# Context mix of a Perceiver cross-attention: high and low context in one 512-column matmul, the halves added on VectorE

## The chip, the cores and the metric

One core of one Trainium2 chip. The metric is the device time of one execution in microseconds; the number to compare with is the median of three runs of the kernel before, 1806.74 us.

## What is computed

The reference is one Perceiver block in float32: cross-attention, self-attention, and an FFN with emulated fp8 weights, each with a residual. Only the cross-attention is touched. Its core, cut to what matters:

```python
q_big = jnp.einsum('bshk,hkq->bshq', q_hk, w_kc_q)
kv_rope = kv_c * cos[None] + _rotate_half(kv_c) * sin[None]
q_r = jnp.einsum('bshq,hqr->bhsr', q_big, W_qr)
k_r = jnp.einsum('bld,hdr->bhlr', kv_rope, W_kr)
scores = jnp.einsum('bhsr,bhlr->bhsl', q_r, k_r)
attn = jax.nn.softmax(scores, axis=-1)
ctx_c = jnp.einsum('bhsl,bld->bhsd', attn, kv_rope)
```

There are 4 batch rows, 16 heads, 128 queries and 2048 context rows of 256 numbers. The last line is the context mix.

## The kernel before, in words

`cross_attention` (L463) works through 64 steps, one for each batch row b and head h; step n is b*16 + h. All matrix products that need float32 accuracy are split: a number is a high part that TensorE takes in one pass and a low part that is the rest, and `product` (L63) makes three matmuls of it: high by high (L66), high by low (L67), low by high (L68).

The work of one head is spread over two steps, so that TensorE always has something. In step n, TensorE's program (`step`, L652) is, in this order:

- scores of head n: four chunks of 512 context rows into four PSUM banks, six 512-column matmuls each (`score_chunk`, L629). Between them stand the transposes of the last two chunks of the probabilities of head n-1 (`turn_chunk`, L618; four 128x128 transposes a chunk, each chunk waiting for exp on ScalarE and for a free bank);
- the mix of head n-1 (`mix`, L638): for each of 16 tiles t of 128 context rows one `product` with the turned probabilities as weights (`pt_hi`, `pt_lo`) and the context `kn` as the moving operand, into the first 256 columns of `o_bank`. `kn[:, t, :]` holds the high half of the context in its first 256 columns and the low half in the other 256. The last matmul of each quarter counts up `summed`;
- the transposes of the first two chunks of head n (8 transposes);
- `turn_out` of head n-1 (L645): wait for `mixed`, then two 128x128 transposes of it.

ScalarE (`step`, L736) moves turned probabilities out of PSUM as the high half (`hi_chunk`, L710), takes exp of the scores (L757), normalises the mix by `normalised` (L715: waits for the last `summed`, reads `o_bank`, multiplies by 1/total, writes `mixed`), makes the high half of chunks 0 and 1 of head n, and copies the turned result back (`result`, L721).

VectorE (`step`, L820) takes the chunk maxima (L812), the low half of the turned probabilities (`lo_chunk`, L814), the total and its reciprocal (L846, L848), and pieces of a task of another stage, the FFN weights: in rows b = 0 and 1 the largest magnitude of two weight tiles a step (L868), in rows 2 and 3 the rounding of one tile (L879, L882, L894). `tile_first` stands ahead of the total, `tile_second` behind the reciprocal, and then come `lo_chunk(n, 0)` and `lo_chunk(n, 1)`.

All engines run their programs in order; the order is written out by hand. Steps are of five kinds. "inside" steps are 56 and run in loops of two, so that every second one ends with a loop jump. Three "row_end" steps (n = 15, 31, 47) also turn the next row's context (`turn_context`, L608) between the quarters of the mix. Three "row_start" steps (n = 16, 32, 48) also round the next row's context to its high half: ScalarE and VectorE take two quarters each (`rows_hi`, L706 and L806), as soon as the mix has read them; GpSimd then makes the low half (`split`, L588) and after that rotates the row after it (`Rope.rotate`). The first step is "start", the last is "end" and drains the last head. SP's queue loads the context of row b+2 when `split` is done, and the weight tiles behind it in the same queue.

Of the kernel before, what the change touches and what calls it, by code (L numbers as in the profile page):

```python
# [22 lines left out]
ALU = mybir.AluOpType  # L23
ACT = mybir.ActivationFunctionType
AX_X = mybir.AxisListType.X

P = 128
B, S, D = 4, 128, 1024
T = B * S
L, DC = 2048, 256  # L30
# [5 lines left out]
LT = L // P  # L36
# [27 lines left out]
def product(pe, out, w_hi, w_lo, m_hi, m_lo, first, last):  # L64

    pe.matmul(out, w_hi, m_hi, start=first, stop=False)  # L66
    pe.matmul(out, w_hi, m_lo, start=False, stop=False)  # L67
    return pe.matmul(out, w_lo, m_hi, start=False, stop=last)  # L68
# [394 lines left out]
def cross_attention(nc, mem, rope, q_abs, ctx_dram, ffn_dram, w_max, w_scale, w_inv, ffn8_dram, latents):  # L463
# [3 lines left out]
    with ExitStack() as own:  # L467
        def sb(name, shape, dt=F32):
            return own.enter_context(nc.sbuf_tensor(f"xa_{name}", shape, dt))
# [5 lines left out]
        kn = sb("kn", [P, LT, 2 * DC], F32R)  # L475
# [2 lines left out]
        qs_hi, qs_lo = two("qs_hi", [P, CT, S], F32R), two("qs_lo", [P, CT, S], F32R)  # L478
        cmax, neg_max = sb("cmax", [P, LQ]), two("neg_max", [P, 1])
        csum, total, inv = two("csum", [P, LQ]), sb("total", [P, 1]), two("inv", [P, 1])  # L480
        mixed = sb("mixed", [P, DC])
        w_tile = two("w_tile", [P, D])
        warm = sb("warm", [P, 2])
        scaled, lift, rounded = sb("scaled", [P, D]), sb("lift", [P, D]), sb("rounded", [P, D], BF16)
# [8 lines left out]
        exp_done, total_ready, inv_ready = [mem.sem(f"xa_{n}") for n in ("exp_done", "total", "inv")]  # L493
        turned, pt_hi_ready, pt_lo_ready = mem.sem("xa_turned"), mem.sem("xa_pt_hi"), mem.sem("xa_pt_lo")
        summed, mixed_ready = mem.sem("xa_summed"), mem.sem("xa_mixed")
        out_turned, out_ready = mem.sem("xa_out_turned"), mem.sem("xa_out_ready")
        w_in = [mem.sem(f"xa_w_in{u}") for u in range(2)]
        w_seen, warm_ready = mem.sem("xa_w_seen"), mem.sem("xa_warm")
# [42 lines left out]
        with nc.Block() as block:  # L541
# [65 lines left out]
            def _(pe):  # L607
# [30 lines left out]
                def mix(n, q):  # L638

                    for t in range(q * QT, (q + 1) * QT):  # L640
                        mm = product(pe, o_bank[:, 0:DC], pt_hi[:, t, :], pt_lo[:, t, :], kn[:, t, 0:DC],
                                     kn[:, t, DC:2 * DC], t == 0, t == LT - 1)
                    mm.then_inc(summed, 1)

                def turn_out(n):  # L645
# [50 lines left out]
            def _(act):  # L696
# [18 lines left out]
                def normalised(n, v):  # L715
                    act.wait_ge(summed, LQ * n + LQ)
                    act.wait_ge(inv_ready, n + 1)
                    act.activation(mixed[:, :], o_bank[:, 0:DC], ACT.Copy, scale=inv[v][:, 0:1])\
                       .then_inc(mixed_ready, 1)

                def result(n, b, h):  # L721
                    act.wait_ge(out_turned, n + 1)
# [70 lines left out]
            @block.vector  # L793
            def _(dve):
                def query(n, b, h, u):
                    dve.wait_ge(qs_hi_ready, n + 1)
                    dve.tensor_tensor(qs_lo[u][:, :, :], query_rows(b, h), qs_hi[u][:, :, :].bitcast(F32),
                                      ALU.subtract).then_inc(qs_lo_ready, 1)

                def context_lo(b, c, banks):  # L800
                    dve.wait_ge(kt_hi_ready, 2 * LQ * b + c + 1)
                    d, rows = chunk(c)
                    dve.tensor_tensor(kt_lo[:, d, rows], banks[c % len(banks)][:, :], kt_hi[:, d, rows].bitcast(F32),  # L803
                                      ALU.subtract).then_inc(kt_lo_ready, 1)

                def rows_hi(q):  # L806
                    rows = slice(q * QT, (q + 1) * QT)
                    dve.tensor_copy(kn[:, rows, 0:DC], rope.kv[:, rows, :]).then_inc(kn_hi_ready[1], 1)

                def max_chunk(n, c):  # L810
                    dve.wait_ge(scored, LQ * n + c + 1)
                    dve.tensor_reduce(cmax[:, c:c + 1], s_bank[c][:, :], AX_X, ALU.max).then_inc(chunk_max, 1)  # L812

                def lo_chunk(n, c):  # L814
                    dve.wait_ge(pt_hi_ready, LQ * n + c + 1)
                    rows = slice(c * QT, (c + 1) * QT)
                    dve.tensor_tensor(pt_lo[:, rows, :], t_bank[c % 2][:, :].rearrange("p (t s) -> p t s", s=S),  # L817
                                      pt_hi[:, rows, :].bitcast(F32), ALU.subtract).then_inc(pt_lo_ready, 1)

                def step(n, b, h, u, kind):  # L820
                    v = 1 - u
                    max_chunk(n, 0)
                    if kind != "start":
                        lo_chunk(n - 1, 2)
                    max_chunk(n, 1)
                    if kind != "start":
                        lo_chunk(n - 1, 3)
                    max_chunk(n, 2)
                    max_chunk(n, 3)
                    dve.wait_ge(chunk_max, LQ * n + LQ)  # L830
                    dve.tensor_reduce(neg_max[u][:, :], cmax[:, :], AX_X, ALU.max, negate=True)\  # L831
                       .then_inc(max_ready, 1)
                    if kind == "row_end":
                        query(n + 1, b + 1, 0, v)
                        for c in range(2 * LQ):
                            context_lo(b + 1, c, t_bank)
                    elif kind != "end":
                        query(n + 1, b, h + 1, v)
                    if kind == "row_start":
                        for q in range(1, LQ, 2):  # L840
                            dve.wait_ge(summed, LQ * n - LQ + q + 1)
                            rows_hi(q)
                    if kind not in ("row_end", "row_start"):
                        tile_first(n, b, u)
                    dve.wait_ge(exp_done, LQ * n + LQ)
                    dve.tensor_reduce(total[:, :], csum[u][:, :], AX_X, ALU.add).then_inc(total_ready, 1)  # L846
                    dve.wait_ge(total_ready, n + 1)
                    dve.reciprocal(inv[u][:, :], total[:, :]).then_inc(inv_ready, 1)  # L848
                    if kind not in ("row_end", "row_start"):
                        tile_second(n, b)  # L850
                    lo_chunk(n, 0)
                    lo_chunk(n, 1)
                    if kind in ("row_end", "row_start"):
                        tile_first(n, b, u)
                        tile_second(n, b)
                        if kind == "row_end" and b == 0:
                            dve.wait_ge(w_seen, FT)
                            fc_scales.vector_first(dve)
                        if kind == "row_end" and b == 1:
                            fc_scales.vector_last(dve)  # L860
                    if kind == "end":
                        lo_chunk(n, 2)
                        lo_chunk(n, 3)

                def largest(n, u):

                    dve.wait_ge(w_in[u], 16 * n + 16)
                    dve.tensor_reduce(w_max[:, bass.ds(2 * n + u, 1)], w_tile[u][:, :], AX_X, ALU.max,  # L868
                                      apply_absolute_value=True).then_inc(w_seen, 1)

                def tile_first(n, b, u):

                    if b < 2:
                        largest(n, 0)
                        return
                    t = n - 2 * H
                    bits = lift[:, :].bitcast(U32)
                    dve.wait_ge(scaled_ready, 2 * t + 2)
                    dve.tensor_scalar(bits, bits, EXPONENT_BITS, HALF_BIT, ALU.bitwise_and, ALU.bitwise_or)\  # L879
                       .then_inc(masked, 1)  # L880
                    dve.wait_ge(masked, t + 1)
                    dve.scalar_tensor_tensor(scaled[:, :], lift[:, :], GRID_MIN, scaled[:, :], ALU.max, ALU.add)\  # L882
                       .then_inc(sum_ready, 1)

                def tile_second(n, b):

                    if b < 2:
                        largest(n, 1)
                        return
                    t = n - 2 * H  # L890
                    dve.wait_ge(sum_ready, t + 1)
                    if type(n) is not int or n > 2 * H:
                        dve.wait_ge(stored, 16 * t)
                    dve.scalar_tensor_tensor(rounded[:, :], lift[:, :], GRID_MIN, scaled[:, :], ALU.max, ALU.subtract)\  # L894
                       .then_inc(rounded_ready, 1)

                dve.memset(warm[:, :], 0.0).then_inc(warm_ready, 1)
                query(0, 0, 0, 0)
                for c in range(2 * LQ):
                    context_lo(0, c, first_banks)  # L900
                for q in range(1, LQ, 2):
                    rows_hi(q)
                steps_by_row(dve, step)


# [978 lines left out]
```

## Time and profile before

| what | us |
|---|---|
| median of 3 runs | 1806.74 (1803.41 to 1810.61) |
| the profiled execution | 1806.79 |
| its span, first to last instruction | 1805.0 |
| time around the span | 1.8 |
| cross-attention's steps, about 183.8 to 1100.2 | 916 |

Busy times of TensorE are modelled: matmuls are pipelined, and the records of neighbours overlap. What a matmul costs is read from the distance between the starts of two that follow each other, not from its record's length. A bracket at the end of a row of the timeline is the idle time of the engine before that instruction, and what ended it.

### The profile page before, as it was taken

To read this page: it belongs to the slowest core of one execution; us is meant where nothing else is said; L and a number is where in the kernel's file an instruction comes from. 1 tells how busy PE (TensorE), PEld (TensorE's weight loads), DVE (VectorE), ACT (ScalarE), POOL (GpSimd) and SP (SyncE) were. 2 spreads that over 40 slices of the span, in tenths; PEclk is the share of its full clock that TensorE was granted. 3 is DMA by queue.
4 is the path that set the end of the run, shared out by engine and by line. 5 is a ranking of instruction groups with operands and counts; after the bars stand their busy time and mean duration, and the time that the engine had idled before them with its cause. 6 is when DMAs were issued, how large, how long until landed. Compare 5 with 4: busy or idle time off the path is not lost. (4 is left out here: it accounts for less than half of the span.)

```text
span 1805.0 us, 27628 instructions
## 1 busy us (share of the span) xinstructions
PE 1675.6 (93%) x9429; PEld 1380.7 (76%) x9440; DVE 1143.9 (63%) x1594; ACT 791.8 (44%) x1592; POOL 414.5 (23%) x203
## 2 busy tenths in 40 slices
PE   6999899998999989999899998998999999994966
PEld 5777799887889878989789995787788878772422
DVE  5333766666666677666777661347766766448897
ACT  3223444443444455656556563234555554222300
POOL 4200710004300054000200001353443442331044
PEclk9999999999999999999999999999999999996999
DMA  6332322213222121111111111343453533222532
GB/s 252 124 118 86 131 70 81 81 47 128 81 70 82 57 105 56 66 52 64 41 53 64 58 41 64 139 154 102 145 205 140 205 143 128 84 68 76 154 93 97
DMA packets 58144, 180.85 MB, mean 100 GB/s; under 512 B 6528, under 2 KB 7680, under 8 KB 57344
## 3 DMA queue, kind: packets, MB, share of 16 engines
q1 hardware_dynamic: 58112, 180.45, 29.5%
q8 instruction: 17, 0.28, 0.1%
q14 instruction: 15, 0.12, 0.0%
HBM read 161.55 MB, written 18.87 MB: 100 GB/s over the span
## 5 line engine op out<-in xcount | busy, mean ns | idle before, releaser
L66 PE MATMUL bank<-xa_kn,xa_pt_hi 128*128 128x256 f32 x1024 | 293.0, 286 | 14.4 <-DVE xa_pt_lo L817 13.4
L67 PE MATMUL bank<-xa_kn,xa_pt_hi 128*128 128x256 f32 x1024 | 291.7, 285 | 0.0
L68 PE MATMUL bank<-xa_kn,xa_pt_lo 128*128 128x256 f32 x1024 | 291.6, 285 | 0.0
L817 DVE TENSOR_TENSOR xa_pt_lo<-bank,xa_pt_hi 128x512 fp32r<-128x512 f32 x256 | 170.6, 688 | 131.9 <-ACT xa_pt_hi L712 131.9
L66 PE MATMUL bank<-xa_kt_hi,xa_qs_hi 128*128 128x512 f32 x512 | 220.5, 431 | 7.5 <-DVE xa_kt_lo L803 3.9
L757 ACT ACTIVATE xa_probs<-bank,xa_neg_max 128x512 f32<-128x512 f32 x256 | 172.6, 687 | 119.8 <-DVE xa_neg_max L831 119.8
L712 ACT CAST xa_pt_hi<-bank 128x512 fp32r<-128x512 f32 x256 | 143.9, 588 | 177.0 <-PE bank L625 177.0
L812 DVE TENSOR_REDUCE xa_cmax<-bank 128x1 f32<-128x512 f32 x256 | 176.3, 690 | 69.9 <-PE bank L68 57.1
L66 PEld LDWEIGHTS bank<-xa_kn,xa_pt_hi 128*128 128x128 f32 x1024 | 198.3, 194 | 19.3 <-DVE xa_pt_lo L817 9.5
L68 PE MATMUL bank<-xa_kt_hi,xa_qs_lo 128*128 128x512 f32 x512 | 203.5, 397 | 0.0
L67 PE MATMUL bank<-xa_kt_lo,xa_qs_hi 128*128 128x512 f32 x512 | 202.7, 396 | 0.0
L67 PEld LDWEIGHTS bank<-xa_kn,xa_pt_hi 128*128 128x128 f32 x1024 | 198.3, 194 | 2.2
L68 PEld LDWEIGHTS bank<-xa_kn,xa_pt_lo 128*128 128x128 f32 x1024 | 198.3, 194 | 0.0
L593 POOL TENSOR_TENSOR xa_kn<-rope_kv,xa_kn 128x1024 fp32r<-128x1024 f32 x16 | 42.2, 2664 | 667.2 <-ACT xa_kn L708 666.5
L66 PE MATMUL bank<-xt_hi,sa_w_hi 128*128 128x512 f32 (+1 forms) x408 | 164.2, 402 | 3.5 <-DVE heads L1424 2.0
L1243 POOL TENSOR_TENSOR sa_w_lo<-sa_w,sa_w_hi 128x1024 fp32r<-128x1024 f32 x48 | 122.9, 2563 | 162.9 <-ACT sa_w_hi L1327 162.9
L1034 POOL TENSOR_TENSOR op_w_lo<-op_w,op_w_hi 128x1024 fp32r<-128x1024 f32 x32 | 76.5, 2394 | 357.2 <-ACT op_w_hi L1012 357.2
L625 PE MATMUL bank<-ident,xa_probs 128*128 128x128 f32 x1024 | 145.3, 275 | 13.7 <-DVE xa_pt_lo L817 7.0
L67 PE MATMUL bank<-xt_lo,sa_w_hi 128*128 128x512 f32 (+1 forms) x408 | 155.1, 380 | 0.0
L68 PE MATMUL bank<-xt_hi,sa_w_lo 128*128 128x512 f32 (+1 forms) x408 | 155.1, 380 | 0.0
L625 PEld LDWEIGHTS bank<-ident,xa_probs 128*128 128x128 f32 x1024 | 121.8, 142 | 34.1 <-issue 13.9
L1047 DVE TENSOR_TENSOR op_s_lo<-heads,op_s_hi 128x512 fp32r<-128x512 f32 x32 | 68.7, 2154 | 106.6 <-ACT op_s_hi L1016 106.6
(160 smaller groups left out, 3196.9 us busy)
## 6 DMA issues: line engine op xcount, KB each, us to landing
xa_w_tile<-in_ffn SPq DMA_DIRECT2D x96, 512.0 KB, 3.3
sa_w<-in_wqkv SPq DMA_DIRECT2D x48, 512.0 KB, 5.0
sa_f_raw<-in_ffn SPq DMA_DIRECT2D x32, 512.0 KB, 4.0
ml_w<-ffn SPq DMA_DIRECT2D x64, 256.0 KB, 2.7
qp_wlat<-in_wlat SPq DMA_DIRECT2D x16, 576.0 KB, 4.2
qp_wq<-in_wq SPq DMA_DIRECT2D x16, 512.0 KB, 4.6
rope_kv<-in_ctx SPq DMA_DIRECT2D x4, 2048.0 KB, 7.8
ffn<-xa_rounded SPq DMA_DIRECT2D x32, 256.0 KB, 2.0
```

Of the source, the lines that this page charges most:

```text
L66: pe.matmul(out, w_hi, m_hi, start=first, stop=False)
L67: pe.matmul(out, w_hi, m_lo, start=False, stop=False)
L68: return pe.matmul(out, w_lo, m_hi, start=False, stop=last)
L593: pool.tensor_tensor(kn[:, rows, DC:2 * DC], rope.kv[:, rows, :], kn[:, rows, 0:DC].bitcast(F32), ALU.subtract)\
L625: mm = pe.transpose(t_bank[c % 2][:, i * P:(i + 1) * P], probs[:, col:col + P], mem.ident[:, :])
L712: act.copy(pt_hi[:, c * QT:(c + 1) * QT, :], t_bank[c % 2][:, :].rearrange("p (t s) -> p t s", s=S)).then_inc(pt_hi_ready, 1)
L757: act.activation(probs[:, c * W:(c + 1) * W], s_bank[c][:, :], ACT.Exp, bias=neg_max[u][:, 0:1], scale=1.0, accum_out=csum[u][:, c:c + 1])\
L812: dve.tensor_reduce(cmax[:, c:c + 1], s_bank[c][:, :], AX_X, ALU.max).then_inc(chunk_max, 1)
L817: dve.tensor_tensor(pt_lo[:, rows, :], t_bank[c % 2][:, :].rearrange("p (t s) -> p t s", s=S), pt_hi[:, rows, :].bitcast(F32), ALU.subtrac ...
L1034: pool.tensor_tensor(w_lo[u][:, :], w[u][:, :], w_hi[u][:, :].bitcast(F32), ALU.subtract).then_inc(w_lo_ready, 1)
L1047: dve.tensor_tensor(s_lo[u][:, :], source(h), s_hi[u][:, :].bitcast(F32), ALU.subtract).then_inc(s_lo_ready, 1)
L1243: pool.tensor_tensor(w_lo[i][:, :], w[i][:, :], w_hi[i][:, :].bitcast(F32), ALU.subtract)\
```

## The change

The mix takes high and low context in one matmul: `pt_hi` as weights and all 512 columns of `kn[:, t, :]` moving, into all 512 columns of `o_bank`. The third term, `pt_lo` by the high context, stays a 256-column matmul into the first half. The first half then holds two of the three terms, the second half the third. The last tile's order is turned round, so that the 512-column matmul closes the sum. ScalarE's `normalised` now reads the second half and writes `mixed_lo`, scaled; a new step on VectorE waits for it, multiplies the first half by 1/total, adds `mixed_lo` and writes `mixed`. It stands behind `tile_second` (in row_end and row_start steps behind the reciprocal) and ahead of `lo_chunk(n, 0)`; in the last step also at the very end. There is one more semaphore.

```diff
-        mixed = sb("mixed", [P, DC])
+        mixed, mixed_lo = sb("mixed", [P, DC]), sb("mixed_lo", [P, DC])
...
+        mixed_lo_ready = mem.sem("xa_mixed_lo")
...
                     for t in range(q * QT, (q + 1) * QT):
-                        mm = product(pe, o_bank[:, 0:DC], pt_hi[:, t, :], pt_lo[:, t, :], kn[:, t, 0:DC],
-                                     kn[:, t, DC:2 * DC], t == 0, t == LT - 1)
+                        if t < LT - 1:
+                            pe.matmul(o_bank[:, :], pt_hi[:, t, :], kn[:, t, :], start=(t == 0), stop=False)
+                        mm = pe.matmul(o_bank[:, 0:DC], pt_lo[:, t, :], kn[:, t, 0:DC], start=False, stop=False)
+                    if t == LT - 1:
+                        mm = pe.matmul(o_bank[:, :], pt_hi[:, t, :], kn[:, t, :], start=False, stop=True)
                     mm.then_inc(summed, 1)
...
                 def normalised(n, v):
                     act.wait_ge(summed, LQ * n + LQ)
                     act.wait_ge(inv_ready, n + 1)
-                    act.activation(mixed[:, :], o_bank[:, 0:DC], ACT.Copy, scale=inv[v][:, 0:1])\
-                       .then_inc(mixed_ready, 1)
+                    act.activation(mixed_lo[:, :], o_bank[:, DC:2 * DC], ACT.Copy, scale=inv[v][:, 0:1])\
+                       .then_inc(mixed_lo_ready, 1)
...
+                def normalised(n, v):
+                    dve.wait_ge(mixed_lo_ready, n + 1)
+                    dve.scalar_tensor_tensor(mixed[:, :], o_bank[:, 0:DC], inv[v][:, 0:1], mixed_lo[:, :],
+                                             ALU.mult, ALU.add).then_inc(mixed_ready, 1)
+
                 def step(n, b, h, u, kind):
...
                     if kind not in ("row_end", "row_start"):
                         tile_second(n, b)
+                    if kind != "start":
+                        normalised(n - 1, v)
                     lo_chunk(n, 0)
                     lo_chunk(n, 1)
...
                     if kind == "end":
                         lo_chunk(n, 2)
                         lo_chunk(n, 3)
+                        normalised(n, u)
```

## Rows read from the trace of the kernel before

**Rows 1.** Busy time of each engine in four stretches, one for each batch row.
```profile
core 0: us, PE busy (x) PEld busy (x) DVE busy (x) ACT busy (x) POOL busy (x), PEclk, DMA share, GB/s
183.80:403.00 219.20, 214.72 (x1413) 193.01 (x1414) 142.69 (x228) 98.14 (x243) 37.34 (x24) 0.98 0.25 82
...
880.80:1100.20 219.40, 210.25 (x1408) 190.44 (x1407) 150.43 (x234) 124.09 (x260) 9.11 (x4) 0.98 0.15 50
```

**Rows 2.** Timeline of TensorE, step 50 of row 3: scores, mix, turns.
```profile
905.96 0.39 PE L67 MATMUL bank<-xa_kt_lo,xa_qs_hi 128*128 128x512 f32 x1
...
908.47 0.28 PE L66 MATMUL bank<-xa_kn,xa_pt_hi 128*128 128x256 f32 x1
...
914.23 1.04 PE L625 MATMUL bank<-ident,xa_probs 128*128 128x128 f32 x8
915.10 0.38 PE L648 MATMUL bank<-ident,xa_mixed 128*128 128x128 f32 x2
915.54 0.49 PE L66 MATMUL bank<-xa_kt_hi,xa_qs_hi 128*128 128x512 f32 x1
```

**Rows 3.** Timeline of VectorE and ScalarE around the same mix's end.
```profile
912.70 1.23 DVE L894 SCALAR_TENSOR_TENSOR xa_rounded<-xa_lift,xa_scaled 128x1024 bf16<-128x1024 f32 x1
...
914.43 0.47 ACT L718 ACTIVATE xa_mixed<-bank,xa_inv 128x256 f32<-128x256 f32 x1 [2.05 <-PE bank L68]
914.86 1.07 ACT L712 CAST xa_pt_hi<-bank 128x512 fp32r<-128x512 f32 x2
...
915.48 1.29 DVE L817 TENSOR_TENSOR xa_pt_lo<-bank,xa_pt_hi 128x512 fp32r<-128x512 f32 x2 [1.55 <-ACT xa_pt_hi L712]
```

**Rows 4.** The waits of the whole span: TensorE's only wait for `mixed`.
```profile
PE bank L648 <- ACT xa_mixed L718: 0.6, 1, 0.6
```

**Rows 5.** Timeline of the drain behind the last mix, where nothing covers.
```profile
1098.84 0.28 PE L68 MATMUL bank<-xa_kn,xa_pt_lo 128*128 128x256 f32 x1
1099.16 0.47 ACT L718 ACTIVATE xa_mixed<-bank,xa_inv 128x256 f32<-128x256 f32 x1 [6.83 <-PE bank L68]
1099.68 0.20 PEld L648 LDWEIGHTS bank<-ident,xa_mixed 128*128 128x128 f32 x2 [0.77 <-ACT xa_mixed L718]
```

**Rows 6.** Groups by line and form: VectorE work on PSUM, 256 and 512 columns.
```profile
L350 DVE TENSOR_TENSOR qp_ab_lo<-bank,qp_ab_hi 128x256 fp32r<-128x256 f32 x16 | 6.6, 414 | 0.0
L1063 DVE TENSOR_TENSOR heads<-bank,heads 128x512 f32<-128x512 f32 x16 | 10.2, 680 | 3.5 <-PE bank L68 3.5
L1805 DVE SCALAR_TENSOR_TENSOR heads<-bank,ml_joint,heads 128x512 f32<-128x512 f32 x8 | 5.6, 746 | 7.0 <-PE bank L1678 7.0
```

**Rows 7.** Timeline of row 2's first steps, GpSimd rotating beside VectorE.
```profile
681.03 1.91 DVE L894 SCALAR_TENSOR_TENSOR xa_rounded<-xa_lift,xa_scaled 128x1024 bf16<-128x1024 f32 x1
...
681.92 0.38 PE L648 MATMUL bank<-ident,xa_mixed 128*128 128x128 f32 x2
...
695.59 0.38 PE L648 MATMUL bank<-ident,xa_mixed 128*128 128x128 f32 x2
...
696.47 2.03 DVE L894 SCALAR_TENSOR_TENSOR xa_rounded<-xa_lift,xa_scaled 128x1024 bf16<-128x1024 f32 x1
...
699.25 1.02 PE L625 MATMUL bank<-ident,xa_probs 128*128 128x128 f32 x4 [1.89 <-DVE xa_pt_lo L817]
```

**Rows 8.** Timeline of row starts: step 32, then steps 16 and 17.
```profile
645.34 2.10 DVE L808 CAST xa_kn<-rope_kv 128x1024 fp32r<-128x1024 f32 x1 [2.19 <-PE bank L68]
...
647.54 0.16 DVE L848 RECIPROCAL xa_inv<-xa_total 128x1 f32<-128x1 f32 x1
...
659.39 0.58 PE L66 MATMUL bank<-xa_kn,xa_pt_hi 128*128 128x256 f32 x1 [5.81 <-DVE xa_pt_lo L817]
...
433.88 1.22 DVE L868 TENSOR_REDUCE w_max<-xa_w_tile 128x1024 f32 x1 [8.12 <-DMA xa_w_tile<-in_ffn]
...
437.29 1.09 PE L625 MATMUL bank<-ident,xa_probs 128*128 128x128 f32 x4 [4.01 <-DVE xa_pt_lo L817]
```

**Rows 9.** Timeline of a row's end, step 15.
```profile
400.90 0.49 ACT L718 ACTIVATE xa_mixed<-bank,xa_inv 128x256 f32<-128x256 f32 x1
...
401.94 0.16 DVE L848 RECIPROCAL xa_inv<-xa_total 128x1 f32<-128x1 f32 x1
...
402.90 0.38 PE L648 MATMUL bank<-ident,xa_mixed 128*128 128x128 f32 x2
```

## The prediction

> **What bounds the kernel now.** I read the stretches by row first [rows 1]: over the four rows of the cross-attention TensorE is busy for 96 to 98 per cent of the time in the shown rows, VectorE for some 65 to 69, ScalarE for less. So TensorE's own program sets the pace, and a step costs what its instructions cost one after the other plus any wait in its order. Then I read TensorE's timeline of one step [rows 2]: scores, mix, eight transposes, the two transposes of the mixed result, and the next scores with hardly a hole. Third come VectorE and ScalarE around the end of the mix [rows 3], because the change puts a second engine between mix and `turn_out`. Last comes the list of waits [rows 4]: in the whole span TensorE waits for `mixed` once, in the drain behind the last head. In the other 63 heads the eight transposes (about 0.87 us, from 914.23 to 915.10) hide ScalarE's pass over the mix.
>
> **What the mix saves on TensorE.** A step has 16 tiles of context rows. Before, a tile is three 256-column matmuls; after, one of 512 and one of 256. The columns stay 768, so only a cost that goes by the matmul is saved. Starts of the mix: 48 matmuls from 908.47 to the first transpose at 914.23 are 5.76 us, 0.120 each [rows 2]. Starts of 512-column matmuls: eleven from 905.96 to 908.47 are 2.51 us, 0.228 each [rows 2]. So a tile goes from 0.360 to 0.348, 12 ns less; a step loses 0.19 us. The combination of a wide and a narrow matmul is not in the trace. Its bounds: nothing saved (the wide one at twice 0.120), and 36 ns, if all that 0.120 and 0.228 have above their columns goes away (the 256 columns between the two cost 0.108, so 0.216 plus 0.108 is 0.324 a tile). I take 12, since both matmuls then cost what they cost in this very step.
>
> The Trainium skill, "TensorE: Matmul & The Clock Gate", section "Back-to-back issue gap", gives an isolated gap of columns over 2.4 GHz plus 2.5 ns, which would make the saving 2.5 ns a tile and my sum below about 1834. The rows above have 12 ns, and they decide.
>
> **What the new chain costs.** Before, ScalarE's pass ends at 914.43 + 0.47 = 914.90 [rows 3]. In the drain, TensorE's weight load starts 0.05 us behind ScalarE's end (1099.16 + 0.47 to 1099.68) [rows 5], and a matmul's result needs the load first, about 0.11 us by the distance of the transposes (0.87 over 8) [rows 2]. So by the wait alone `turn_out` could start at 915.06; it starts at 915.10, behind the eight transposes. The cover is used up but for 0.04 us.
>
> After, VectorE's pass comes on top. ScalarE's pass keeps its width and length. The signal from ScalarE to VectorE takes 0.03 to 0.05 us as elsewhere in this step (the first high half ends at about 915.43, VectorE starts at 915.48) [rows 3]; I take 0.03. VectorE's operation on 256 columns of PSUM, with a scalar by row and a second operand, is not in the trace. A two-operand pass over 256 columns takes 0.414, over 512 columns 0.680, and the three-operand one over 512 columns 0.746 [rows 6]. 0.746 less the 0.266 that 256 columns cost is 0.48. Bounds: 0.41 (no dearer than two operands) and 0.75 (the full width). The signal on to TensorE is as long as the one that it replaces. So a step waits 0.03 + 0.48 - 0.04 = 0.47 us more. TensorE is in order and nothing stands in front of that wait any more; behind it are the next scores and with them everything else, so the whole chain of a step moves by it.
>
> **Where it is paid.** Of 56 inside steps, 53 pay 0.47: 24.9 us. VectorE is ready in them: its rounding ends at 913.93, one microsecond before ScalarE [rows 3].
>
> Steps 34 and 35 are dearer. GpSimd rotates context beside VectorE, whose rounding takes 1.91 and 2.03 us in place of 1.23 [rows 3, 7] and ends only at 682.94 and 698.50, behind the point at which `turn_out` ran (681.92 and 695.59) [rows 7]. The new pass is queued behind it. Step 34: 682.94 + 0.48 + 0.05 + 0.11 is 683.58, 1.66 late. Step 35: 698.50 + 0.64 is 699.14, 3.55 late, but 1.89 of that is already waited for afterwards, at 699.25 [rows 7]; 1.66 remains. Together 3.3 us.
>
> Row starts 32 and 48: VectorE rounds context until 647.4, so `turn_out` comes some 2 us later, but TensorE waits 5.8 us for VectorE later in the step anyway [rows 8]. What counts is VectorE's unbroken chain, longer by one pass: 2 x 0.48 = 1.0 us. Steps 16 and 17 pay nothing: a wait of 8.1 us for a weight tile, whose load is queued on SP behind that of the next context, holds VectorE until 433.88, and TensorE 4.0 us until 437.29 [rows 8]. Nor do they gain, so 62 of 64 mixes count. Row ends (15, 31, 47) pay nothing: ScalarE's pass ends at 401.39, the reciprocal at 402.10, the new pass by about 402.6, and `turn_out` runs at 402.90 behind the wait for the turned context [rows 9]. The step "end" hides it behind its own waits; the final drain shows it bare: 0.03 + 0.48 = 0.5 us.
>
> What waits behind the new wait on VectorE is `lo_chunk(n, 0)`. It starts at 915.48 because ScalarE's high half comes then [rows 3]; the new pass would run from 914.93 to 915.41. That costs nothing. No DMA is moved; SP's queue and GpSimd's get no new instruction.
>
> **Sum.** 62 mixes x 16 tiles x 12 ns = 11.9 us less. 24.9 + 3.3 + 1.0 + 0.5 = 29.7 us more. Net 17.8 us more, on a profiled time of 1806.8 us (span 1805.0 and 1.8 around it), which is the median of the runs within 0.1: 1824.6 us, about 1 per cent slower. A measurement of this kernel can tell about 0.5 per cent, 9 us, from no change.
>
> **Rivals.**
> *Part of the wait is hidden (0.13).* Every second inside step ends with a loop jump: between `turn_out` at 915.10 and the next scores at 915.54 lie 0.44 us [rows 2] for 0.22 us of transposes. If that hole is not behind the wait but runs beside it, 27 steps pay 0.2 less, 5.4 us; with VectorE's pass at its lower bound (0.07 less in 53 steps, 3.7 us) the net is +8.7: 1815.5. For it: the hole is there. Against it: the jump follows `turn_out` in TensorE's program, and the wait blocks that program.
>
> *The weight loads were the limit of the narrow matmuls (0.06).* Then the wide matmul hides the load of the next, and a tile costs 0.324: 62 x 16 x 36 ns = 35.7 us less. With VectorE's pass at its lower bound the added time is 26 us: net -9.7, 1797. It decides once a tile saves over 30 ns. For it: transposes of only 128 columns still come 0.109 apart [rows 2], so loads do have a limit near the 0.120 of the mix. Against it: the 512-column matmuls of the scores, whose columns leave room for the load, still cost 12 ns above 0.216. The Trainium skill, same page and section, has a sustained 131 ns for 512 columns in a stream of loads and matmuls; that would save far more, but the 0.228 here speak against it.
>
> *Nothing is saved (0.08).* The wide matmul costs two narrow ones. Net +29.7: 1836.5. Against it: 0.228 for such a matmul just ahead of the mix.
>
> That the edit doesn't do what it says can be left out: fewer matmuls are in the program.
>
> **How the numbers follow.** The forecast itself has 0.73. Its own range: VectorE's pass from 0.41 to 0.55, a tile's saving from 6 to 16 ns, gives about 1816 to 1835. The range goes from 1811 to 1836; it takes in most of the partly hidden case and the edge of the case without saving, and leaves out the wide upper bound of 0.75, which would need the full width. Faster by over 0.5 per cent: 0.05, the weight-load case at its full size. Within: 0.14, the partly hidden case (0.13) and the rest of the weight-load one. Slower: 0.81, the forecast and the case without saving.
>
> **What would show it.** In the changed kernel's timeline a tile of the mix should take 0.348 us (0.228 and 0.120 between starts), and the mix 5.57 us instead of 5.76. `turn_out` should start about 0.47 us behind the end of the eight transposes, with a wait of TensorE for VectorE's `mixed` in over 50 steps, 25 to 30 us in total. VectorE's pass should take about 0.48 us. The distance from one step's scores to the next should grow by about 0.28 us. I am wrong if TensorE's wait for `mixed` stays near nothing, if a tile takes 0.33 or less, or if the steps of rows 2 and 3 lengthen by more than those of rows 0 and 1 beyond steps 32 to 35.

## The result and the profile after

The changed kernel takes 1829.32 us (median of four runs, 1827.08 to 1830.16) against 1806.56 us of the kernel before beside it (1803.41 to 1810.61): a ratio of 1.0123, 95% interval 1.0101 to 1.0145, some 22.8 us slower. The forecast was 1824.6. The profiled execution took 1830.16 us with a span of 1828.4, so the span grew by 23.4 us; 21.44 of them lie between the first `turn_out` and the last one of the cross-attention (209.02 to 1099.68 before, 208.91 to 1121.12 after).

First the stretches of rows 0 and 3 in the changed kernel, between the same events as in [rows 1], columns as there:

```profile
183.80:408.30 224.50, 216.74 (x1177) 179.82 (x1178) 149.84 (x244) 99.89 (x245) 37.16 (x24) 0.99 0.24 80
...
897.72:1121.70 223.98, 212.95 (x1152) 176.81 (x1152) 156.25 (x246) 125.43 (x259) 7.00 (x3) 0.98 0.14 49
```

TensorE has some 240 matmuls fewer in a row, but is busy for 2.0 to 2.7 us more: a busy PE is not a PE that works, since the ends of matmuls are modelled. What counts is that the stretches are 5.3 and 4.6 us longer at the same granted clock (0.98 to 0.99), so the clock is not what made them longer.

TensorE's timeline of step 50, the same step as in [rows 2]: start, duration, line, output and inputs, and in brackets the idle time with its releaser.

```profile
924.51 0.39 PE L643 MATMUL bank<-xa_kn,xa_pt_hi 128*128 128x512 f32 x1
924.74 0.28 PE L644 MATMUL bank<-xa_kn,xa_pt_lo 128*128 128x256 f32 x1
924.86 0.40 PE L643 MATMUL bank<-xa_kn,xa_pt_hi 128*128 128x512 f32 x1
...
930.16 1.03 PE L626 MATMUL bank<-ident,xa_probs 128*128 128x128 f32 x8
931.40 0.44 PE L652 MATMUL bank<-ident,xa_mixed 128*128 128x128 f32 x2 [0.21 <-DVE xa_mixed L826]
931.99 0.49 PE L66 MATMUL bank<-xa_kt_hi,xa_qs_hi 128*128 128x512 f32 x1
```

The mix takes 930.16 - 924.51 = 5.65 us, where it was 5.76. The eight transposes take up to 0.87 us again, but `turn_out` starts 1.24 us behind their start instead of 0.87, and the next scores start 1.83 us behind that same start instead of 1.31 [rows 2]. The bracket says 0.21 only, because it counts from the modelled end of the transposes; the distance of starts is the measure. VectorE and ScalarE around the same end, which answer to [rows 3]:

```profile
928.75 1.23 DVE L906 SCALAR_TENSOR_TENSOR xa_rounded<-xa_lift,xa_scaled 128x1024 bf16<-128x1024 f32 x1
...
930.36 0.47 ACT L722 ACTIVATE xa_mixed_lo<-bank,xa_inv 128x256 f32<-128x256 f32 x1 [1.94 <-PE bank L646]
930.79 1.07 ACT L716 CAST xa_pt_hi<-bank 128x512 fp32r<-128x512 f32 x2
...
930.87 0.48 DVE L826 SCALAR_TENSOR_TENSOR xa_mixed<-bank,xa_inv,xa_mixed_lo 128x256 f32<-128x256 f32 x1 [0.89 <-ACT xa_mixed_lo L722]
931.41 1.29 DVE L821 TENSOR_TENSOR xa_pt_lo<-bank,xa_pt_hi 128x512 fp32r<-128x512 f32 x2
```

The chain reads off: ScalarE ends at 930.83, VectorE starts 0.04 later, ends at 931.35, and TensorE starts at 931.40. VectorE's pass for the whole span, by line and form, and the waits (engine and line, releaser: total us, times, longest):

```profile
L826 DVE SCALAR_TENSOR_TENSOR xa_mixed<-bank,xa_inv,xa_mixed_lo 128x256 f32<-128x256 f32 x64 | 30.8, 482 | 56.3 <-ACT xa_mixed_lo L722 56.3
```

```profile
DVE xa_mixed L826 <- ACT xa_mixed_lo L722: 56.3, 55, 6.5
PEld bank L652 <- DVE xa_mixed L826: 40.2, 61, 4.8
PE bank L652 <- DVE xa_mixed L826: 25.7, 61, 4.6
```

TensorE waited for `mixed` once before [rows 4]; now it waits 61 times.

### The profile page after: what moved, and what is told of

Read it like the earlier page. It is cut to its first block and busy times, and to the rows that moved or that the text cites. A ratio compares the mean times of both kernels' runs of the same rounds, so it can differ in the third digit from the quotient of the medians.

```text
span 1828.4 us, 25644 instructions
## 1 busy us (share of the span) xinstructions
PE 1682.7 (92%) x8405; PEld 1323.6 (72%) x8416; DVE 1163.6 (64%) x1658; ACT 797.3 (44%) x1592; POOL 414.0 (23%) x203
## 5 line engine op out<-in xcount | busy, mean ns | idle before, releaser
L643 PE MATMUL bank<-xa_kn,xa_pt_hi 128*128 128x512 f32 x960 | 347.5, 403 | 9.7 <-DVE xa_pt_lo L821 9.5
L644 PE MATMUL bank<-xa_kn,xa_pt_lo 128*128 128x256 f32 x1024 | 279.2, 283 | 0.0
L643 PEld LDWEIGHTS bank<-xa_kn,xa_pt_hi 128*128 128x128 f32 x960 | 182.8, 190 | 55.7 <-DVE xa_pt_lo L821 7.8
L66 PEld LDWEIGHTS bank<-xa_kt_hi,xa_qs_hi 128*128 128x128 f32 x512 | 97.6, 191 | 31.2 <-issue 13.0
L68 PEld LDWEIGHTS bank<-xa_kt_hi,xa_qs_lo 128*128 128x128 f32 x512 | 97.4, 190 | 22.5
```

The costliest lines, as they stand in the source:

```text
L643: pe.matmul(o_bank[:, :], pt_hi[:, t, :], kn[:, t, :], start=(t == 0), stop=False)
L644: mm = pe.matmul(o_bank[:, 0:DC], pt_lo[:, t, :], kn[:, t, 0:DC], start=False, stop=False)
```

## The experiments

Each is told with one number beside its total: the mean distance from one head's first exponent pass on ScalarE to the next, over the same 43 inside steps in every profile (3 to 14, 20 to 30, 38 to 46 and 52 to 62), odd and even steps apart, since TensorE's program jumps back once in two of them. A distance is named after the step whose pass ends it, so the jump lies in the odd ones. The total is less sharp: from the last head's exponent pass to the end of the span, where the kernels are alike, the profiles differ by up to 7 us (721.3 before, 723.5 after, 728.5 at most). Each ratio is taken to the kernel before run beside it (1805.04 to 1806.94 us).

| kernel | median us | ratio to before (95%) | odd step | even step | mean |
|---|---|---|---|---|---|
| before | 1806.56 | | 13.64 | 13.26 | 13.43 |
| after | 1829.32 | 1.0123 (1.0101 to 1.0145) | 14.04 | 13.59 | 13.80 |
| e3_chain_only | 1836.68 | 1.0157 (1.0137 to 1.0178) | 14.15 | 13.70 | 13.91 |
| e4_wide_one_pass | 1800.84 | 0.9969 (0.9959 to 0.9979) | 13.53 | 13.15 | 13.32 |
| e1_wide_late | 1795.45 | 0.9938 (0.9924 to 0.9951) | 13.13 | 13.13 | 13.13 |
| e2_old_late | 1796.20 | 0.9942 (0.9929 to 0.9955) | 13.24 | 13.24 | 13.24 |
| e6_before_unrolled | 1799.51 | 0.9968 (0.9956 to 0.9979) | 13.26 | 13.26 | 13.26 |
| e7_after_unrolled | 1820.49 | 1.0084 (1.0066 to 1.0101) | 13.59 | 13.60 | 13.59 |
| e5_grouped_late | 1794.22 | 0.9935 (0.9921 to 0.9949) | 13.09 | 13.09 | 13.09 |
| e8_early_pass | 1795.37 | 0.9935 (0.9922 to 0.9949) | 13.09 | 13.09 | 13.09 |

Theory: the time is VectorE's pass as a wait in front of `turn_out`, less a small gain of the mix. Rival: the added work on VectorE, or the mix itself, costs it.

**The new tail alone.** The kernel before with its three narrow matmuls, but ScalarE writes `mixed_lo` and VectorE follows with the same pass; it joins the two by their maximum, which leaves the value as it is.

```diff
-                    act.activation(mixed[:, :], o_bank[:, 0:DC], ACT.Copy, scale=inv[v][:, 0:1])\
-                       .then_inc(mixed_ready, 1)
+                    act.activation(mixed_lo[:, :], o_bank[:, 0:DC], ACT.Copy, scale=inv[v][:, 0:1])\
+                       .then_inc(mixed_lo_ready, 1)
...
+                def normalised(n, v):
+                    dve.wait_ge(mixed_lo_ready, n + 1)
+                    dve.scalar_tensor_tensor(mixed[:, :], o_bank[:, 0:DC], inv[v][:, 0:1], mixed_lo[:, :],
+                                             ALU.mult, ALU.max).then_inc(mixed_ready, 1)
```

> The kernel before with its three 256-column matmuls a tile, but with the two-engine tail: ScalarE writes the scaled mix, VectorE takes the larger of its own scaled copy and that one, which is the same number. Wait theory: the whole price of the tail without the mix's saving, about 0.475 us in each of some 50 steps and a few us at row starts: 1806.5 + 22.8 + 7 = about 1836. If the wide mix itself is what costs time: 1806 to 1810.

Its timeline has the wait at the same length as the changed kernel's, 1.25 us from the transposes to `turn_out`:

```profile
934.97 1.03 PE L626 MATMUL bank<-ident,xa_probs 128*128 128x128 f32 x8
936.22 0.44 PE L649 MATMUL bank<-ident,xa_mixed 128*128 128x128 f32 x2 [0.21 <-DVE xa_mixed L823]
```

In place of the 13.433 us of before, a step takes 13.908: 0.475 us longer, 0.44 in even steps and 0.51 in odd ones, and the total 30.6 us above the 1806.08 of the kernel before beside it. That is near the 29.7 us that the forecast had for the tail, with no wide matmul in the program.

**The wide mix alone.** The changed kernel with the tail of before on the first half; the product of high probabilities with low context is computed and not added.

```diff
-                    act.activation(mixed_lo[:, :], o_bank[:, DC:2 * DC], ACT.Copy, scale=inv[v][:, 0:1])\
-                       .then_inc(mixed_lo_ready, 1)
+                    act.activation(mixed[:, :], o_bank[:, 0:DC], ACT.Copy, scale=inv[v][:, 0:1])\
+                       .then_inc(mixed_ready, 1)
...
-                    if kind != "start":
-                        normalised(n - 1, v)
```

> The wide mix with the old tail: ScalarE alone normalises the first half of the bank. Left out: the term high probabilities by low context, which lies in the second half. Wait theory with 7 ns a tile: 1806.5 - 7 = 1799.5; with the 12 ns of the forecast: 1794.5; if a wide and a narrow matmul cost as much as three narrow ones: 1806. If the wide mix itself costs time: above 1815.

TensorE's timeline at a step's end:

```profile
904.68 1.03 PE L625 MATMUL bank<-ident,xa_probs 128*128 128x128 f32 x8
905.55 0.38 PE L651 MATMUL bank<-ident,xa_mixed 128*128 128x128 f32 x2
```

`turn_out` is back at 0.87 us. A step is 0.110 us shorter than before: 7 ns for each of 16 tiles. The total, 5.2 us below the 1806.08 beside it, is near what 7 ns gives, and far from the 1794.5 of 12 ns. The two halves of the change add up: 0.475 - 0.110 = 0.365, and the changed kernel has 0.368.

**`turn_out` later.** The transposes of a head's mixed result move behind the first score chunk of the next step, so that scores cover the pass. For this row 0 is taken out of the loop over rows and its first two inside steps are written out, since the first has nothing to turn yet; the cut shows the steps alone.

```diff
                     score_chunk(n, u, 0, kind == "start")
+                    if type(n) is not int or n >= 2:
+                        turn_out(n - 2)
                     if kind != "start":
                         turn_chunk(n - 1, 2)
...
-                    if kind != "start":
-                        turn_out(n - 1)
                     if kind == "end":
+                        turn_out(n - 1)
```

On the changed kernel (the added work stays, the wait is covered):

> The changed kernel with the transposes of the mixed result moved behind the first score chunk of the next step. Wait theory (TensorE standing still between mix and turn_out is the loss): the 1.4 us of scores cover the wait, and only the mix's saving of some 7 ns a tile is left, 64 x 0.11 = 7 us: about 1799.5 us, TensorE's wait for mixed near 0. VectorE theory (its extra pass of 0.48 us a step, 31 us in all, delays its own work): the pass is still there, so the time stays near 1829. If the wide mix saves nothing: about 1806.

On the kernel before:

> The kernel before, mix and one-engine tail unchanged, with the same move of turn_out behind the first score chunk. Wait theory: eight transposes already hid the old tail, so nothing is to be had: 1806 within 3 us. If the move by itself is worth something (loop jump, order), it shows here: 1800 or less would mean that a gain of the sister run is not the mix's.

```profile
902.66 1.04 PE L631 MATMUL bank<-ident,xa_probs 128*128 128x128 f32 x8
...
903.37 0.48 DVE L832 SCALAR_TENSOR_TENSOR xa_mixed<-bank,xa_inv,xa_mixed_lo 128x256 f32<-128x256 f32 x1 [0.89 <-ACT xa_mixed_lo L728]
...
903.46 0.47 PE L66 MATMUL bank<-xa_kt_hi,xa_qs_hi 128*128 128x512 f32 x1
...
904.92 0.38 PE L657 MATMUL bank<-ident,xa_mixed 128*128 128x128 f32 x2
```

The fence is the timeline of TensorE and VectorE in the first of the two, at a step's end. VectorE's pass ends at 903.85, one microsecond ahead of `turn_out`. VectorE does as much as in the changed kernel and the total is 34 us lower, so its work costs nothing where it is covered: the rival falls. The total is also 4 us below the 1799.5 that the wait theory gave. The reason is in the second run, whose expectation missed: the move alone was to be worth nothing and brought 10 us, down to 1796.2. The steps show where: 13.64 and 13.26 became 13.24 in both kinds. What went away is the 0.38 us of every second step. So the comparison that counts for the mix is 13.13 against 13.24, again 0.11 a step. In the totals that gain is not seen (1795.45 and 1796.20): outside the 43 steps the wide kernel's profile lost 2.8 us against the other, at the starts of rows 1 and 2 above all, and 1.8 us more ahead of the first exponent pass, where the two are alike.

**No loop jump.** TensorE's inside steps of a row are written out; nothing else changes. This tests whether the 0.38 us is the jump.

```diff
             def inner(b):
-                with engine.Fori(0, H // 2 - 1) as k:
+                for k in range(H // 2 - 1):
```

On the kernel before, then on the changed one:

> The kernel before with TensorE's inside steps of a row written out, so that 28 loop jumps become at most one a row. Jump theory (TensorE's program stands at the wait for mixed and can't run ahead over the jump, so the jump costs 0.39 us in every second step, 13.65 against 13.26): 28 x 0.39 = 10.9 us less, about 1795, as with the late turn_out. If steps alternate for another reason (the two query buffers): 1806.

> The changed kernel with the same steps written out. Jump theory: its odd and even steps (14.05 and 13.59) become alike at 13.59, 28 x 0.46 = 12.9 us less: about 1816, still 20 us above the unrolled kernel before, because the wait for VectorE stays in every step. If the wait were costly only through the jump: about 1795, as the unrolled kernel before. If the jump is not it: 1829.

TensorE's timelines at a step's end, one of each:

```profile
902.43 1.04 PE L625 MATMUL bank<-ident,xa_probs 128*128 128x128 f32 x8
903.30 0.38 PE L648 MATMUL bank<-ident,xa_mixed 128*128 128x128 f32 x2
903.44 0.48 PE L66 MATMUL bank<-xa_kt_hi,xa_qs_hi 128*128 128x512 f32 x1
```

```profile
907.29 1.03 PE L626 MATMUL bank<-ident,xa_probs 128*128 128x128 f32 x8
908.54 0.44 PE L652 MATMUL bank<-ident,xa_mixed 128*128 128x128 f32 x2 [0.21 <-DVE xa_mixed L826]
908.73 0.48 PE L66 MATMUL bank<-xa_kt_hi,xa_qs_hi 128*128 128x512 f32 x1
```

The first fence is the kernel before, written out, at the step's end: scores follow `turn_out` by 0.14 us instead of 0.44 [rows 2]. Its steps are 13.26 throughout, as the jump theory said, and the cross-attention of its profile is 12.3 us shorter (879.3 instead of 891.6 from first to last exponent pass). The median gained 5.5 us only, half of what that theory gave, and the profiled execution was the fastest of the seven; where the rest went is not shown. The second is the changed kernel, written out: the jump is gone (0.19 instead of 0.59), the 1.25 us to `turn_out` stays in every step, odd or even, and the steps are 13.59 throughout. So wait and jump add up; neither hides behind the other. The written-out changed kernel gained 8.8 us, between what the jump theory and its rivals expected; in the cross-attention alone it gained 12.1 us (901.0 instead of 913.1 from first to last exponent pass).

**Wide and narrow in groups.** On top of the later `turn_out`: four wide matmuls, then four narrow ones in each quarter of the mix, and in the last quarter the narrow ones first.

```diff
-                    for t in range(q * QT, (q + 1) * QT):
-                        if t < LT - 1:
...
+                    for part in ((narrow, wide) if q == LQ - 1 else (wide, narrow)):
+                        for t in tiles:
+                            mm = part(t)
```

> The wide mix with the late turn_out, but in each quarter the four wide matmuls first and the four narrow ones behind them (in the last quarter the other way round). In the mix a wide matmul took 0.2355 from start to start and a narrow one 0.117, where 0.2275 and 0.120 stood for them in the scores and the old mix. If the change of width between neighbours makes the wide one dearer, grouping gives 5 ns a tile back, 1024 x 5 = 5 us: about 1790. If the wide matmul costs 0.2355 in this mix wherever it stands: 1795, as the ungrouped sister run.

TensorE's timeline of one mix; matmuls of one line that follow each other stand in one row with their count:

```profile
1063.43 1.07 PE L649 MATMUL bank<-xa_kn,xa_pt_hi 128*128 128x512 f32 x4
1064.33 0.64 PE L653 MATMUL bank<-xa_kn,xa_pt_lo 128*128 128x256 f32 x4
1064.81 1.09 PE L649 MATMUL bank<-xa_kn,xa_pt_hi 128*128 128x512 f32 x4
...
1069.02 1.04 PE L631 MATMUL bank<-ident,xa_probs 128*128 128x128 f32 x8
```

Four wide ones take 0.90 us and four narrow ones 0.48: 0.225 and 0.120 each. The mix takes 5.59 us, some 0.05 less than in alternation, and the step 0.04 less. The direction is that of the expectation that a change of width makes the wide matmul dearer; why it does was not tried. The totals (1794.22 and 1795.45, with intervals that overlap) can't tell it from nothing.

**The pass ahead of the weight tile.** On top of that: in step 17, VectorE does the new pass before it waits for the weight tile of the feed-forward block.

```diff
+                    early = type(n) is int and n == H + 1
+                    if early:
+                        normalised(n - 1, v)
                     if kind not in ("row_end", "row_start"):
                         tile_first(n, b, u)
...
-                    if kind != "start":
+                    if kind != "start" and not early:
                         normalised(n - 1, v)
```

> The grouped mix and the later turn_out, and in step 17 VectorE does the new pass on the mixed context before it waits for the weight tile of the feed-forward block, where it stood behind that wait until now. Theory: in the changed kernel turn_out of step 16 lost 4.6 us because the pass stood behind VectorE's wait for that DMA. Then TensorE's wait for the mixed context in steps 17 and 18 (6.1 us with turn_out later) goes to under 1 us, and steps 16 to 18 are some 2 us shorter, or their time is lost a step later to the weight tile itself. Total some 1792 us, against 1794 to 1795 without this edit: less than the runs can separate, so the wait decides and not the total. Rival: TensorE's wait there is owed to the weight tile's other users and not to the pass; then the wait stays at 4 us or more and the steps at their length.

```profile
424.35 0.48 DVE L841 SCALAR_TENSOR_TENSOR xa_mixed<-bank,xa_inv,xa_mixed_lo 128x256 f32<-128x256 f32 x1 [5.20 <-ACT xa_mixed_lo L737]
...
425.90 0.38 PE L666 MATMUL bank<-ident,xa_mixed 128*128 128x128 f32 x2
...
428.30 1.22 DVE L898 TENSOR_REDUCE w_max<-xa_w_tile 128x1 f32<-128x1024 f32 x1 [3.47 <-DMA xa_w_tile<-in_ffn]
...
431.64 1.09 PE L634 MATMUL bank<-ident,xa_probs 128*128 128x128 f32 x4 [5.36 <-DVE xa_pt_lo L836]
```

The fence is the timeline of VectorE and TensorE in step 17. TensorE's wait for the mixed context is gone (5.21 us in the grouped kernel), so the pass did stand behind the tile. But the stall only moved to the next thing that VectorE owes, 5.36 us, and steps 16 to 18 did not get shorter: 55.60 us against 54.85. The tile comes at 428.30 in both. Behind the stall the windows of the two kernels (grouped, then this one; the granted clock is the third number from the end) differ:

```profile
432.00:436.00 4.00, 4.00 (x15) 3.25 (x15) 2.05 (x4) 0.96 (x2) 2.63 (x3) 0.53 0.58 163
436.00:440.00 4.00, 4.00 (x21) 3.33 (x20) 2.71 (x5) 0.90 (x3) 3.92 (x3) 1.00 0.00 0
```

```profile
432.00:436.00 4.00, 4.00 (x15) 3.31 (x14) 2.06 (x4) 0.59 (x1) 3.46 (x3) 0.50 0.50 153
436.00:440.00 4.00, 4.00 (x16) 3.19 (x16) 1.71 (x4) 0.89 (x2) 3.84 (x4) 0.80 0.00 0
```

TensorE runs at half clock (1.2 GHz) after the stall, and in the second kernel for longer: it did 16 matmuls in 436 to 440 where the other did 21. It was 0.46 us ahead at 431.64 (its transposes stand at 432.10 in the other); when the mix starts it is 0.62 behind (439.49 against 438.87).

## Why the forecast came near, step by step

**The wait: right in place, and in size partly by luck.** 0.47 us was forecast for each inside step; the tail alone costs 0.475. But that is 0.44 of wait, by the even steps of the tail alone and by 13.59 - 13.26 + 0.11 of the written-out kernels, and 0.07 more of jump in every second step, which the forecast did not have. That the two make 0.475 is luck. Nor do the 0.44 stand where the forecast put them: `turn_out` starts 0.38 later behind the transposes (1.25 against 0.87), not 0.47, and the rest lies between it and the next scores (0.19 against 0.14 where there is no jump). VectorE's pass was put at 0.48 and takes 0.482, the signal at 0.03 and takes 0.04. The wait stands in 61 places where over 50 were named. That its listed total, 25.7 us, lies in the 25 to 30 named is luck too: 54 of the 61 are listed with 0.21 each, from the modelled end of the transposes, and the other seven make 14 us of it.

**The mix: the term that was mis-sized.** 12 ns a tile was forecast, 7 were saved, seen in the changed kernel (5.65 us a mix), in the wide mix alone and in 13.13 against 13.24. The step that failed is "both matmuls then cost what they cost in this very step". In alternation a wide one takes 0.23 to 0.24 us until the narrow one starts (924.51 to 924.74), and the narrow one 0.12; in groups the mix takes 5.59 us where 5.57 was forecast. Why alternation is dearer stays open. Over 62 mixes of 16 tiles, 5 ns are 5.0 us; the median is 4.7 us above the forecast, and the other misses nearly cancel. The isolated gap of the Trainium skill, "TensorE: Matmul & The Clock Gate", section "Back-to-back issue gap", gave 2.5 ns; the traces have 7, and the sum by it, about 1834, was 5 us off to the other side.

**The rest, in part by offsetting misses.** Distances between `turn_out` of consecutive steps, summed, after less before:

| steps | forecast us | measured us |
|---|---|---|
| 48 plain inside steps | 13.3 | 17.7 |
| row ends 15, 31, 47 | -0.6 | 0.3 |
| 16 to 18 | 0.3 | 1.05 |
| 32, 33, 48, 49 | 1.1 | 1.3 |
| 34 to 36 | 3.2 | 0.7 |
| 63 and the drain | 0.1 | 0.5 |

The plain steps grew by 0.37 us each where 0.28 was forecast; 0.08 of the difference is the mix. The forecast's "steps 34 and 35 are dearer" failed. In step 34 the pass did wait behind the long rounding, as forecast:

```profile
691.53 1.90 DVE L906 SCALAR_TENSOR_TENSOR xa_rounded<-xa_lift,xa_scaled 128x1024 bf16<-128x1024 f32 x1
693.36 0.47 DVE L826 SCALAR_TENSOR_TENSOR xa_mixed<-bank,xa_inv,xa_mixed_lo 128x256 f32<-128x256 f32 x1
...
693.88 0.44 PE L652 MATMUL bank<-ident,xa_mixed 128*128 128x128 f32 x2 [1.49 <-DVE xa_mixed L826]
...
708.35 1.22 DVE L906 SCALAR_TENSOR_TENSOR xa_rounded<-xa_lift,xa_scaled 128x1024 bf16<-128x1024 f32 x1
...
710.03 0.44 PE L652 MATMUL bank<-ident,xa_mixed 128*128 128x128 f32 x2 [0.72 <-DVE xa_mixed L826]
```

But the rounding of step 35 came later for it, 16.82 us behind that of step 34 instead of 15.44, and took 1.22 us and no longer 2.03 [rows 7]: GpSimd's last pass ended at 707.06, ahead of it, where it had run until 697.42, beside it, before. The wait for VectorE at 699.25 [rows 7] has no counterpart. `turn_out` of step 36 came 3.34 us nearer to that of step 35, so the stall moved ahead by a step instead of growing. The forecast credited the 1.89 us of the shown wait only, in step 35, and left out what follows from it. Most of that is the clock behind the stall; the windows of the kernel before, then of the changed one (the granted clock is again the third number from the end):

```profile
697.00:701.00 4.00, 2.11 (x9) 1.58 (x8) 3.37 (x5) 0.59 (x1) 0.43 (x1) 0.79 0.17 66
701.00:705.00 4.00, 4.00 (x18) 3.17 (x17) 2.29 (x4) 1.67 (x3) 0.00 (x0) 0.78 0.00 0
```

```profile
692.00:696.00 4.00, 2.29 (x11) 1.55 (x10) 3.02 (x4) 1.44 (x4) 3.92 (x3) 0.94 0.17 66
696.00:700.00 4.00, 4.00 (x17) 3.29 (x16) 1.74 (x3) 0.59 (x1) 3.84 (x4) 0.64 0.00 0
```

TensorE ran at half clock (0.50, that is 1.2 GHz) from 700 to 702 in the kernel before and from 696 to 698 in the changed one, which then has 1.00 from 700 to 724. The two groups of transposes that follow `turn_out` of step 35 start 3.38 us apart in the kernel before and 1.83 apart in the changed one; there it is the two behind `turn_out` of step 34 that start 2.99 apart. So 1.89 of wait and 1.55 of slower work went away between steps 35 and 36.

"Steps 16 and 17 pay nothing" missed a part of the mechanism. The forecast saw VectorE held by the tile, but not that `turn_out` would now stand behind the same wait:

```profile
438.71 1.22 DVE L880 TENSOR_REDUCE w_max<-xa_w_tile 128x1024 f32 x1 [6.55 <-DMA xa_w_tile<-in_ffn]
...
441.29 0.47 DVE L826 SCALAR_TENSOR_TENSOR xa_mixed<-bank,xa_inv,xa_mixed_lo 128x256 f32<-128x256 f32 x1
...
441.82 0.69 PE L652 MATMUL bank<-ident,xa_mixed 128*128 128x128 f32 x2 [4.58 <-DVE xa_mixed L826]
```

TensorE now stops ahead of `turn_out` and the first score chunk, where it had both done [rows 8]. What that is worth can't be told: by the exponent passes steps 16 to 18 take 54.51 us before, 55.25 after, but 54.56 with the tail alone and 54.54 in the changed kernel written out, which have the pass in the same place, and 53.3 to 56.2 over all kernels here.

**The rivals.** "Nothing is saved" fails by the 0.11 us a step. "Weight loads the limit" needed over 30 ns a tile and got 7. "Part of the wait is hidden by the jump" fails, as the forecast had argued against it: the jump comes on top of the wait, with 0.45 us a jump in the changed kernel (14.04 against 13.59), where it was 0.38 before (13.64 against 13.26).

Some 2 us of the 23.4 by which the span grew lie behind the cross-attention; the kernels here differ by up to 7 us there without any edit in it, so they are not put down to the change.

**What would have paid.** With `turn_out` behind the first score chunk the wide mix beats both kernels: 1795.45 us, and 1794.22 with the groups. But nearly all of that is the move: the kernel before with the same move has 1796.20.

## What to carry to other kernels

A pass added between two engines costs nearly its whole length (0.44 us here for a pass of 0.48) once the work that covers the handover is used up: read the slack (under 0.1 us here) before counting saved matmuls, and if it is gone, give the consumer other work first. Price a new mixture of instructions by rows of the same mixture; rows of each kind alone were 5 ns a tile too good. And look at alternate steps apart: a period of two in a loop that is unrolled by two was worth 10 us here with the move (5.5 us written out), where the wide mix by itself brought 5.

## What the runs showed that I had not expected

- A loop jump on TensorE costs 0.38 us (before) to 0.45 us (after) each time in the kernels in which `turn_out` and its wait stand directly ahead of it: 13.64 against 13.26 in before, 13.26 in all steps once written out. With `turn_out` moved behind the jump, the last wait ahead of it is for probabilities that are long ready, and it costs nothing that the steps show: 13.24 in both kinds. Why a wait in that place exposes it was not tried.
- Alternating widths cost more than groups of one width: 5.65 us a mix against 5.59, for the same 32 matmuls.
- After a stall of 5 us TensorE's granted clock was 0.50 to 0.53 in the next 4 us, and how long it stayed low differed between two kernels with nearly the same stall (1.00 and 0.80 in the 4 us after that).
